# Attention and expert feed-forward in one kernel: transposes, number formats, head layout, row routing and issue order rewritten

### What does this kernel compute?

```python
x = x + xattn(layernorm(x), ctx)          # 16 x 256 x 256
#   q1, k1, v1 = x1 @ Wq1, x1 @ Wk1, x1 @ Wv1;  k2, v2 = x2 @ Wk2, x2 @ Wv2
#   k, v = concat(k1, k2), concat(v1, v2)
#   out = softmax(q1 k^T / 8) v;  return out @ Wo + bo
x = x + ffn(layernorm(x))
#   h = layernorm(x) * gamma + beta
#   w -> clip(round(w / mean|w|), -1, 1) * mean|w|     (each row of each matrix)
#   shared = silu(h @ sw1.T) @ sw2.T
#   probs = softmax(h @ router_w.T);  e = argmax(probs)
#   return shared + max(probs) * (silu(h @ ew1[e].T) @ ew2[e].T)
```

### What was edited?

The whole kernel is written out unit by unit, and every job has a unit of its own.

- Transposes move from TensorE to transposing transfers of f16 data: probabilities (128x1024, the pair side by side, for each unit), normalised x, context, attention output, h, the quantised matrices, and the experts' rows straight from DRAM.
- The pair of the probabilities is now made before the transpose: its high part on ScalarE, its low part on GpSimd.
- Projection weights and inputs are f16 pairs in place of f32r pairs.
- Scores: three products on 64 rows for each head, two heads side by side on the two halves of the rows, in place of two products on 128 rows; the copies that stacked q and k are gone. The maximum is taken for two units at once.
- Each batch's tokens are ranked within the batch, and GpSimd scatters their rows (residual, probability, id, f16 pair of h) to the experts' regions in DRAM; a short table remains after the last batch.
- The experts' gate is a Silu activation in place of Tanh and a product; for the quantising, the sum of absolute values moves from ScalarE to VectorE.

```diff
-w_hi = sb("w_hi", [P, 5, DC, INNER], F32R)
-w_lo = sb("w_lo", [P, 5, DC, INNER], F32R)
+w_hl = sb("w_hl", [P, 5, 2, DC, INNER], F16)
...
-for k in range(KB):
-    last = nc.tensor.transpose(PT[s][:, k * P:(k + 1) * P], probs[s][:, k * P:(k + 1) * P], ident[:, :])
...
-a_(pt_hi[(u + 1) % 2][:, :, :], PT[(u + 1) % 2][:, :].rearrange("p (k i) -> p k i", k=KB),
-   ACT.Copy).then_inc(pt_hi_ready, 1)
...
-v.tensor_tensor(pt_lo[s][:, :, :], PT[s][:, :].rearrange("p (k i) -> p k i", k=KB),
-                pt_hi[s][:, :, :], ALU.subtract).then_inc(pt_lo_ready, 1)
...
+def probs_hi(u):
+    act.wait_ge(probs_ready, u + 1)
+    if u >= 3:
+        act.wait_ge(p_turned[(u - 3) % 4], 16 * ((u - 3) // 4 + 1))
+    a_(p_hl[u % 3][:, 0, :], probs[u % 3][:, :], ACT.Copy).then_inc(p_hi_ready, 1)
...
+def probs_lo(u):
+    pool.wait_ge(p_hi_ready, u + 1)
+    g.tensor_tensor(p_hl[u % 3][:, 1, :], probs[u % 3][:, :], p_hl[u % 3][:, 0, :], ALU.subtract)\
+        .then_inc(p_lo_ready, 1)
...
+def turn_probs(g):
+    sp.wait_ge(p_lo_ready, g + 1)
+    at_least(sp, pv_done, g - 3)
+    sp.dma_start_transpose(pt[:, g % 4, :, :], flat(p_hl[g % 3][:, :, :], "p a k -> p (a k)"))\
+        .then_inc(p_turned[g % 4], 16)
...
-for k in range(2):
-    last = mm(S[u % 2][:, :], q_st[par][:, h, k, ib * P:(ib + 1) * P], k_st[par][:, h, :],
-              start=(k == 0), stop=(k == 1))
+for n, (hq, hk) in enumerate(((0, 0), (0, 1), (1, 0))):
+    for e in range(2):
+        half = slice(e * DH, (e + 1) * DH)
+        last = mm(S2[q % 2][:, e, :], qs[half, hq, c, i * P:(i + 1) * P], ks[half, hk, c, :],
+                  start=(n == 0), stop=(n == 2))
...
+v.tensor_reduce(neg_max[:, q % 4, :], S2[q % 2][:, :, :], AX.X, ALU.max, negate=True).then_inc(max_ready, 1)
...
+g.indirect_dma_start(out=rows, out_offset=bass.IndirectOffsetOnAxis(ap=dest[b % 2][:, i:i + 1], axis=0),
+                     in_=rec[b % 2][:, i, :], in_offset=None,
+                     bounds_check=E * ROOM - 1, oob_is_err=False).then_inc(rows_out[b % 2], 16)
...
+sp.dma_start_transpose(e_ht[r], rows[bass.ds(first, P), HROW:REC].bitcast(F16)).then_inc(e_turned[r], 16)
...
+a_(e_gate[a % 2], e_up[a % 2], ACT.Silu, scale=2.0 / HSCALE).then_inc(e_g, 1)
```

More of the change, by code:

```diff
@@ L35 @@
 UNITS = TB * HEADS
+ALL_UNITS = B * UNITS
+PAIRS = ALL_UNITS // 2
 E, FW = 8, 512
@@ L39 @@
 QSCALE = DH ** -0.5
+WSCALE = 64.0
 HSCALE = 16.0
 RSCALE = 64.0
-TILES = B * TB
-SLOTS = TILES + E - 1
-RING = 8
-OUTS = 4
[L46 to L68, removed]
+SLOTS = B * TB + E - 1
+PAD = P
+ROOM = PAD + B * T
+ABSENT = 8192
+RES, META, HROW, REC = 0, D, D + 8, 2 * D + 8
+XRING = 4
+ERING = 6
+OUTS = 4
+Q0, Q1, K0, V2, K1, K2, V3, K3, V0, V1 = range(10)
+FRONT_AT = {Q0: -14, Q1: -12, K0: -10, V2: -9, K1: -8, K2: -6, V3: -4, K3: -3, V0: -2, V1: 0}
+FRONT = 10
+LOAD_AT = -30
+C_HI_AT = -24
+C_LO_AT = -23
+STATS_X_AT = -22
+POW_X_AT = -21
+NORM_X_AT = -20
+X_LO_AT = -19
+TURN_X_AT = -18
+TURN_C_AT = -17
+O_HI_AT = (13, 21)
+O_LO_AT = (14, 22)
+TURN_O_AT = (15, 23)
+WO_AT = (17, 25)
+X2_AT = (18, 26)
+STATS_2_AT = (19, 26)
+POW_2_AT = 27
+H_AT = 28
+H_HI_AT = 29
+H_LO_AT = 29
+TURN_H_AT = 30
+ROUTE_AT = 32
+LOGITS_AT = 33
+HOT_AT = 34
+EXP_AT = 34
+ESUM_AT = 36
+UP_AT = (35, 37)
+US_AT = (36, 38)
+GATE_HI_AT = (37, 39)
+GATE_LO_AT = (38, 40)
+RANK_AT = 39
+DEST_AT = 40
+ID_AT = 41
+DOWN_AT = 43
+RES_AT = 44
+RESIDUAL_AT = 45
+SCATTER_AT = 46
+RAW_AT = -5
+ABS_AT = 5
+SCALE_AT = 6
+UNDER_AT = 8
+TERN_AT = 10
+TURN_W_AT = 11
+DIAG_AT = 12
+ROWSCALE_AT = 13
+ROWSCALE_OUT_AT = 14
+WEIGHT_AT = (-17, -16, -15, -11, -7, -3)
+ROUTER_AT = -9
+GAMMA_AT = -5
+BETA_AT = -1
+PADS_AT = 1
+FIRST, LAST = -36, (B - 1) * UNITS + SCATTER_AT + 2
+LAG = 4
 def xattn_ffn(nc, x, ctx_in, wq1, wk1, wv1, wk2, wv2, wo, bo, sw1, sw2, ew1, ew2, router_w, gamma, beta, out):
-    rows = nc.dram_tensor("rows", [B * T, 2 * D], F32, kind="Internal").ap()
+    rows = nc.dram_tensor("rows", [E * ROOM, REC], F32, kind="Internal").ap()
     with ExitStack() as ctx:
@@ L144, in xattn_ffn @@
         rs2 = sb("rs2", [P, TB], F32)
[L145 to L151, removed]
+        h = sb("h", [P, TB, D], F32)
+        rec = [sb(f"rec{i}", [P, TB, REC], F32) for i in range(2)]
+        ht = sb("ht", [P, 2 * DC, T], F16)
@@ new lines, in xattn_ffn @@
+        logits = sb("logits", [P, TB, E], F32)
+        top = sb("top", [P, TB], F32)
+        score = sb("score", [P, TB, E], F32)
+        best = sb("best", [P, TB], F32)
+        hot16 = sb("hot16", [P, TB, E], F16)
+        exps = sb("exps", [P, TB, E], F32)
+        esum = sb("esum", [P, TB], F32)
+        base = sb("base", [P, 2, E], F32)
+        place = sb("place", [P, TB, E], F32)
+        dest_f = sb("dest_f", [P, TB], F32)
+        dest = [sb(f"dest{i}", [P, TB], U32) for i in range(2)]
@@ L166, in xattn_ffn @@
+        steps = sb("steps", [P, E], F32)
+        left = sb("left", [P, SLOTS], F32)
+        absent = sb("absent", [P, SLOTS], I32)
+        slot_idx = sb("slot_idx", [P, SLOTS], I32)
+        S2 = [psum(f"S2_{i}", [P, 2, KEYS]) for i in range(2)]
+        O = psum("O", [P, 512])
+        FB = [psum(f"FB{i}", [P, 512]) for i in range(2)]
+        TBK = psum("TBK", [P, 512])
         const_ready = sem("const_ready")
         weights_in = [sem(f"weights_in{i}") for i in range(6)]
-        bo_in = sem("bo_in")
@@ L193, in xattn_ffn @@
[L193 to L205, removed]
@@ L321, in matrix_of, with due @@
-        def matrix_of(f):
-            return 1 if is_static(f) and f == 0 else f + 2
-        def split_product(o, pairs):
-            terms = [t for (lh, ll, rh, rl) in pairs for t in ((lh, rh), (lh, rl), (ll, rh))]
-            for n, (l, r) in enumerate(terms):
-                mm = nc.tensor.matmul(o, l, r, start=(n == 0), stop=(n == len(terms) - 1))
-            return mm
+            if value > 0:
+                eng.wait_ge(s, value)
+        def due(s, at, low=0, high=B):
+            b, rest = divmod(s - at, UNITS)
+            return b if rest == 0 and low <= b < high else None
@@ new lines, in raw_due, with front_due, matrix, split_product @@
+        def raw_due(s, at):
+            n = due(s, at, -2, B)
+            return None if n is None else n + 2
+        def front_due(s, later):
+            for j, at in FRONT_AT.items():
+                b = due(s, at + later)
+                if b is not None:
+                    return b, j
+            return None
+        def matrix(n):
+            return (E, n == 1) if n < 2 else ((n - 2) // 2, n % 2 == 1)
+        def split_product(o, pairs, start=True):
+            terms_ = [t for (lh, ll, rh, rl) in pairs for t in ((lh, rh), (lh, rl), (ll, rh))]
+            for n, (l, r) in enumerate(terms_):
+                last = nc.tensor.matmul(o, l, r, start=(start and n == 0), stop=(n == len(terms_) - 1))
+            return last
@@ L466, in _ @@
-            slots(sp, body)
+            load_x(1)
+            for s in range(FIRST, LAST):
+                if 0 <= s - 2 < ALL_UNITS:
+                    turn_probs(s - 2)
+                if (b := due(s, TURN_X_AT)) is not None:
+                    turn_x(b)
+                if (b := due(s, TURN_C_AT)) is not None:
+                    turn_c(b)
+                for i in range(TB):
+                    if (b := due(s, TURN_O_AT[i])) is not None:
+                        turn_o(b, i)
+                if (b := due(s, TURN_H_AT)) is not None:
+                    turn_h(b)
+                if (n := raw_due(s, TURN_W_AT)) is not None:
+                    turn_ternary(n)
+                if (b := due(s, LOAD_AT, 1)) is not None:
+                    if b >= 2:
+                        load_x(b)
+                    load_c(b)
+                if s == PADS_AT:
+                    clear_pads()
+                if (n := raw_due(s, RAW_AT)) is not None and n >= 1:
+                    load_raw(n)
@@ new lines, in _ @@
+            for i in range(2):
+                sp.wait_ge(rows_out[i], 16 * TB * (B // 2))
+            sp.wait_ge(pads_out, 16)
+            sp.wait_ge(table_ready, 1)
+            for a in range(SLOTS):
+                r, n = a % ERING, a // ERING
+                first = sp.value_load(start_i[0:1, a:a + 1], min_val=0, max_val=E * ROOM - P)
+                at_least(sp, e_up_full, a - ERING + 1)
+                sp.dma_start_transpose(e_ht[r], rows[bass.ds(first, P), HROW:REC].bitcast(F16)).then_inc(e_turned[r], 16)
+                at_least(sp, e_out, a - ERING + 1)
+                sp.dma_start(e_rec[r], rows[bass.ds(first, P), 0:HROW]).then_inc(e_loaded[r], 16)
@@ new lines, in _ @@
+            for s in range(FIRST, LAST):
+                if 0 <= s - 1 < ALL_UNITS:
+                    probs_lo(s - 1)
+                if (b := due(s, POW_X_AT)) is not None:
+                    pow_x(b)
+                if (b := due(s, POW_2_AT)) is not None:
+                    pow_2(b)
+                if (b := due(s, C_LO_AT)) is not None:
+                    c_lo(b)
+                for i in range(TB):
```

(236 more changed lines are left out.)

1603 lines of the change are left out of this document (575 added, 1028 removed).

### Where does the old version spend its time?

One profiled execution on the slowest core, in us unless ns is written; L12 is line 12 of the kernel. 1 busy time (PEld: TensorE's weight loads), 2 busy tenths in 40 slices (PEclk: granted clock), 3 DMA queues, 4 the chain that ended last, 5 costly groups with the idle time before them and its releaser, 6 DMA issues.

```text
span 983.1 us, 25583 instructions
## 1 busy us (share of the span) xinstructions
PE 838.5 (85%) x8790; PEld 703.4 (72%) x8790; DVE 777.1 (79%) x1617; ACT 675.1 (69%) x1536; POOL 293.9 (30%) x293
## 2 busy tenths in 40 slices
PE   3579999998999899989999998999999753588883
PEld 2457888787878687979788887888787541366662
DVE  4377988886888788878878886888887626799995
ACT  4376787876787778777777876787877711278883
POOL 1100131413131313222131313131412233357773
PEclk9899999998999999999999998999999955799998
DMA  6414132322233232324142423243221000234420
GB/s 203 129 44 108 45 108 82 101 74 84 79 105 76 88 75 88 96 69 116 53 115 62 112 68 87 65 108 81 88 68 58 12 22 1 81 105 130 126 84 18
DMA packets 70578, 81.46 MB, mean 83 GB/s; under 512 B 10019, under 2 KB 59693, under 8 KB 70450
## 3 DMA queue, kind: packets, MB, share of 16 engines
q1 hardware_dynamic: 65170, 66.10, 23.9%
q0 software_dynamic: 5280, 13.64, 4.6%
HBM read 35.40 MB, written 13.50 MB: 50 GB/s over the span
## 4 chain that ended last, share of the span: by engine, by line
PE 62%; DVE 16%; issue 8%; ACT 7%; DMA 2%; POOL 2%; SPq 1%; DVEq 1%; ACTq 0%; POOLq 0%
PE FB L330 20%; PE PT L1253 11%; PE S L1243 8%; PE TBK L330 5%; DVE x L1114 3%; PE O L1264 2%; PE O L1266 2%; PE O L1265 2%; ACT pt_hi L717 2%; DVE k_stage L1124 2%; DVE w_raw L1128 2%; ACT probs L723 2%; PE TBK L1327 2%; PE TBK L1328 2%; PE TBK L1320 1%
## 5 line engine op out<-in xcount | busy, mean ns | idle before, releaser
L1081 DVE TENSOR_TENSOR pt_lo<-PT,pt_hi 128x512 f16<-128x512 f32 x256 | 175.2, 685 | 42.3 <-ACT pt_hi L717 38.1
L717 ACT ACTIVATE pt_hi<-PT 128x512 f16<-128x512 f32 x256 | 153.1, 598 | 69.8 <-PE PT L1253 69.6
L1253 PE MATMUL PT<-ident,probs 128*128 128x128 f32 x1024 | 161.6, 281 | 38.1 <-ACT probs L723 22.8
L1068 DVE TENSOR_REDUCE neg_max<-S 128x1 f32<-128x512 f32 x256 | 174.4, 681 | 8.8 <-PE S L1243 8.8
L723 ACT ACTIVATE probs<-S,neg_max 128x512 f32<-128x512 f32 x256 | 177.3, 693 | 3.3 <-DVE neg_max L1068 3.1
L1243 PE MATMUL S<-k_st,q_st 128*128 128x512 f16 x512 | 155.3, 385 | 8.1 <-DMA k_st<-k_stage 8.1
L1253 PEld LDWEIGHTS PT<-ident,probs 128*128 128x128 f32 x1024 | 115.7, 142 | 64.5 <-ACT probs L723 40.2
L330 PE MATMUL FB<-xt_hi,w_hi 128*128 128x256 f32 x384 | 124.0, 323 | 7.3 <-DVE v_st L889 6.8
L1264 PE MATMUL O<-v_st,pt_hi 128*128 128x64 f16 x1024 | 118.6, 195 | 1.1 <-DVE pt_lo L1081 1.1
L1266 PE MATMUL O<-v_st,pt_lo 128*128 128x64 f16 x1024 | 118.2, 194 | 0.0
L1265 PE MATMUL O<-v_st,pt_hi 128*128 128x64 f16 x1024 | 118.2, 194 | 0.0
(11 more groups left out here) (231 smaller groups left out, 2268.1 us busy)
## 6 DMA issues: line engine op xcount, KB each, us to landing
q_st<-q_stage SPq DMA_DIRECT2D x128, 128.0 KB, 2.3
k_st<-k_stage SPq DMA_DIRECT2D x256, 64.0 KB, 2.0
rows<-row SPq DMA_DIRECT2D x16, 512.0 KB, 2.9
w_raw<-in_L_ffn_expert_w SPq DMA_DIRECT2D x15, 512.0 KB, 4.1
c_in<-in_ctx SPq DMA_DIRECT2D x16, 256.0 KB, 2.7
x_in<-in_x SPq DMA_DIRECT2D x16, 256.0 KB, 2.7
xb<-in_x SPq DMA_DIRECT2D x16, 256.0 KB, 2.7
k_st<-in_L_xattn_Wk SPq DMA_DIRECT2D x2, 512.0 KB, 8.4
```

The costliest lines, as they stand in the source:

```text
L717: a_(pt_hi[(u + 1) % 2][:, :, :], PT[(u + 1) % 2][:, :].rearrange("p (k i) -> p k i", k=KB), ACT.Copy).then_inc(pt_hi_ready, 1)
L1068: v.tensor_reduce(neg_max[:, u % 4:u % 4 + 1], S[u % 2][:, :], AX.X, ALU.max, negate=True)\
L1081: v.tensor_tensor(pt_lo[s][:, :, :], PT[s][:, :].rearrange("p (k i) -> p k i", k=KB), pt_hi[s][:, :, :], ALU.subtract).then_inc(pt_lo_read ...
L1253: last = nc.tensor.transpose(PT[s][:, k * P:(k + 1) * P], probs[s][:, k * P:(k + 1) * P], ident[:, :])
```

### What were the times without the change?

| | us |
|---|---|
| median of 3 runs | 982.8 |
| span of the profiled execution | 983.1 |
| busy PE (matmul) | 838.5 |
| busy VectorE (DVE) | 777.1 |
| busy ScalarE (ACT) | 675.1 |
| busy GpSimd (POOL) | 293.9 |

### What did the forecast say?

TensorE was taken to bound the batches before; after the change the engines lie close together. 45 us for the start, 672 for batches, 35 for drain and table and 115 for experts made 867, say 870 us, between 800 and 1,110.

### Faster or slower?

The kernel now needs 5.0% more time.

The changed kernel took 1032.31 us (median of 4 runs, 1025.05 to 1033.75) beside 983.17 us for the kernel before: ratio 1.0496, 95% interval 1.0461 to 1.053. It is 49 us slower.

The account below looks back on a forecast made before the run.

Parts of the forecast that it names:

- TensorE bounds the kernel before, and falls to 38 us a batch: Batches: TensorE, busy 286.79 of 300 us, loses transposes of 7 and about 2 us, gains 3.4 us, falls to about 38.
- VectorE at 34 us a batch: Batches: VectorE, about 39 us, loses 16 times 0.685 us of pt_lo, gains quantising and routing steps: about 34 us.
- GpSimd at 29 us a batch: Batches: GpSimd gains 16 subtractions of about 1 us each and comes to some 29 us.
- 42 us a batch: Batches: engines lie close together, so 42 us a batch, with something lost to hand-overs; 672 us for all batches.
- Transfers need 20 us a batch and stay hidden: Batches: about 22 transposing transfers of 256 KB, 5.6 MB, at about 281 GB/s need 20 us and stay hidden.
- The strongest way to slower: Transposing transfers: 1,024 pieces at 58 ns make 3.7 us each, 82 us a batch, the kernel about 1,500 us.
- Drain and table 35 us: After the batches: routing's 50 us shrinks to about 10, plus some 25 us to drain the last batch.
- Experts 115 us: Expert stage: 133 us, bounded by VectorE at 116.38, loses a split and a product on VectorE: about 115 us.

### Why was the prediction wrong?

The forecast was 870 us, faster; the kernel took 1032 us, slower. The main cause of the measured outcome: the low part of the probabilities' f16 pair, made on GpSimd from SBUF 256 times, holds up VectorE's instructions between SBUF operands, and VectorE had become the engine that leads the batches. With that subtraction cut to 8 of 512 columns, and the rest of the low part left at zero, the kernel took 965.5 us, faster than the kernel before; with full-size subtractions of idle data added behind it, 1038.4 us. The 73 us between them are more than the whole loss of 49 us. That it works through VectorE shows where GpSimd's work stayed as it was and only three small instructions a batch, two of them held up, went from VectorE to ScalarE: the kernel took 1009.8 us, 22.5 us less.

- **TensorE bounds the kernel before, and falls to 38 us a batch: right.** The transposes, 7 and 2 us a batch, left, and its busy share fell from 96% to 74% at 52.9 us a batch, 39 us. That the number fits so well is partly luck: the forecast reckoned with rows at a granted clock of 0.98, and the 39 us were measured at 0.85 to 0.87.
- **VectorE at 34 us a batch: wrong, the step that failed.** It was busy 468.6 of 600 us, 41 us a batch. The forecast priced its instructions as though GpSimd were not there. Instructions of 2 to 16 columns took up to 1.13 us where 0.17 is their own time, 5.6 us a batch. Normalising x, 256 columns at a time, took 0.67 and 0.72 us and 0.41 with the subtraction at 8 columns, another 1.1 us a batch. Without both, VectorE would be at about the 34 us forecast (an estimate: 41.3 less 6.7).
- **GpSimd at 29 us a batch: near, but read wrongly.** It came to 32 us of 52.9. The forecast asked only whether GpSimd has room for the work; what cost was that VectorE waits while it runs.
- **42 us a batch, with "something lost to hand-overs": wrong.** From first to last maximum a batch took 50.3 us, 127 us more in all than forecast for 16. About half of it comes from the hold-up by this one subtraction: the cut to 8 columns took off 67 us, or 4.2 us a batch, and the time that VectorE's small instructions and the normalising of x lose fell by 4.1. Late readers are the next: attention output and h were read one unit too early behind bunched transfers, and moving jobs took off 29 us alone and 15 us with the subtraction cut. With both edits a batch still took 45.1 us. GpSimd's other subtractions then still hold up VectorE for 2.7 us a batch, about what is left over 42; whether these are the last 3 us wasn't tested.
- **Transfers need 20 us a batch and stay hidden: mis-sized.** The forecast took the old queue's 281 GB/s. 64.3% of 16 engines' span over 420,024 packets is 25 ns a packet, so 1,024 pieces take 1.6 us and 22 transfers 35 us a batch. They stayed within the batch, but not out of the way: with the probabilities' transfers left out the kernel took 1000.3 us, 32 us less.
- **The strongest way to slower, each 256-byte piece at 58 ns and 1,500 us in all: not what happened.** The pieces cost less than half of that. The kernel became slower by a way that the forecast hadn't named.
- **Drain and table 35 us: 61 us.** After the last maximum no next batch covers the last one's jobs, which follow each other with transfers of 2.5 to 4.3 us between them. **Experts 115 us: 122.6 us**, no longer bounded by VectorE: from 912 to 1010 us the queue holds 64% of the chain of waits. It issues a transposing and a plain transfer for each tile in turn, 39 tiles from 907.9 to 1010.4 us, 2.7 us a tile (starts and durations of some issues of the changed kernel):

```profile
960.78 1.23 SPq L454 DMA_TRANSPOSE k_hl<-rows  x1
962.19 0.43 SPq L456 DMA_DIRECT2D k_hl<-rows  x1
963.34 1.22 SPq L454 DMA_TRANSPOSE k_hl<-rows  x1
```

The Trainium skill's page "SBUF — State Buffer", section "SBUF: two separate sides", says that VectorE and GpSimd share a pair of SBUF ports as an exclusive lock: whichever starts first has it for its whole instruction, and the other fully blocks. On VectorE's side, it says, this goes for instructions in a two-port performance mode, and for those with two SBUF inputs against a GpSimd instruction that reads SBUF. The trace agrees: a scaling of 2 columns that began 0.12 us after a GpSimd subtraction ended 0.02 us after it, at 1.06 us, while reductions from PSUM and SBUF kept their 1.21 us.

The Trainium skill's page "DMA: Bandwidth & Descriptors", section "Latency and other measured facts", gives 261 GB/s for transposing transfers with a non-contiguous middle dimension, measured on one kernel, and some 350 to 400 GB/s for contiguous ones. Here the queue, plain transfers included, moved 126.35 MB in 64.3% of the span, 191 GB/s while busy; the measurement decides.

### What carries over to other kernels?

Work moved to an idle GpSimd isn't free for VectorE: before giving GpSimd an elementwise job between SBUF operands for every unit, count how many of VectorE's SBUF instructions will start under it, and add up to GpSimd's whole duration for each, however small it is. Where busy time is that close between engines, look at instructions whose duration differs between two traces at the same shape; a mean of 1.1 us for two columns is a wait that the profile counts as work. And a transposing transfer that lands 3 us after its issue wants its reader placed one unit further back than the next free unit, away from other transfers of the same queue.

### What did the runs show of the hardware?

- The smallest instruction pays the same hold-up as a large one: 1,064 to 1,128 ns for 2 or 4 columns, against 156 to 170 ns. Not all pay: the maximum over PSUM (1,215 ns), the reduction of 1,024 columns in SBUF (1,210 ns, minimum 1,209) and reciprocals (168 ns) kept their time.
- The hold-up goes both ways: a subtraction of GpSimd that began 0.02 us after a VectorE instruction of 1.21 us with two SBUF inputs took 2.20 us, where the median of its kind is 1.16 us.
- A transposing transfer of 256 KB within SBUF occupies the issuing queue for 1.25 us and lands after 3.3 us; 1,024 pieces at 25 ns over 16 engines are 1.6 us. Issued behind five others within 7.3 us, that of the attention output landed after 4.9 us.
- The six score products for two heads, on the two halves of the rows, took 0.82 us from first start to last end in one stretch of the timeline and 1.46 us in another. In turn, at the 0.43 us that two products took before, they would need 1.29 us, so the two halves ran together at least there.
- TensorE's granted clock in the batches fell from 0.98 to between 0.85 and 0.87 as it came to wait: after 4.7 us of waiting for the attention output, the 12 products of the output projection took 2.56 us, where the kernel before took 1.38, so they ran at the lower of the two clock levels. TensorE had idle time there, and what this cost wasn't tested.
